# A fused conv, mixture-of-experts and conv block: routing in three parts, and two transposes moved within a block's loop

### What is the reference?

```
x = x + gate(ln(x)) * ln(x)            # covariance pooling, 16 pairs of images
t = tokens(x)                          # 8192 tokens of 64
t = t + moe(ln(t))                     # moe(u) = u + sum_e combine[:, e] * y_e(u)
x = x + conv(ln(x))                    # eight shifted products, joined
t = t + ffn(ln(t))                     # eight experts, weights common to a batch position

# moe, 8 experts, 2 chosen for each token:
probs = softmax(tokens @ router_w.T)
rw, re = top_k(probs, 2); rw = rw / rw.sum(-1)
combine = zeros((N, 8)).at[arange(N)[:, None], re].set(rw)
for e in range(8):
    y = gelu(tokens @ w1[e] + b1[e]) @ w2[e] + b2[e]
    out = out + combine[:, e:e + 1] * y
```

### What was edited?

The routing is cut into three parts: part 0 ends after the step that marks the second highest logits (steps 1 to 9), part 1 is steps 10 to 14, part 2 the last two. Two of the eight statistics move from part 0 to part 1, between its steps. DVE does a block's last product between parts 0 and 1, the aggregation after part 1, and part 2 of the next block's routing only after round 0's product of the present block. On PE the transposes of the tokens of block b+2 and of the combine weights of block b+1 move behind round 1 of block b and round 3 of block b-1. On ACT both copies move behind the gelu of round 1 and `evac_y`, and change places. One wait of `moe_back` asks for one copy more, since that copy now stands behind `evac_y`.

```diff
--- before.py
+++ after.py
@@ -774,22 +774,23 @@
                     moe_stat(ahead, 5)
                     step(7, 6)
                     v.tensor_reduce(mx(1), by_e(tmp), AX.X, ALU.max).then_inc(route_step, 1)
-                    moe_stat(ahead, 6)
                     step(8, 7)
                     wait(dve, route_tanh, b)
                     TT(mx(4), mx(1), mx(0), ALU.subtract).then_inc(route_step, 1)
                     TT(by_e(one2), by_e(tmp), bc(mx(1)), ALU.is_equal).then_inc(route_step, 1)
-                    moe_stat(ahead, 7)
+                if part == 1:
                     step(10, 9)
                     TT(one2, one2, rank[:, :], ALU.mult).then_inc(route_step, 1)
+                    moe_stat(ahead, 6)
                     step(11, 10)
                     v.tensor_reduce(mx(3), by_e(one2), AX.X, ALU.max).then_inc(route_step, 1)
+                    moe_stat(ahead, 7)
                     step(12, 11)
                     TT(by_e(one2), by_e(one2), bc(mx(3)), ALU.is_equal).then_inc(route_step, 1)
                     step(13, 12)
                     TT(diff, one2, one1[:, :], ALU.subtract).then_inc(route_step, 1)
                     TT(both[:, :], one1[:, :], one2, ALU.add).then_inc(route_step, 1)
-                if part == 1:
+                if part == 2:
                     dve.wait_ge(route_tanh, b + 1)
                     step(15, 14)
                     TT(by_e(diff), by_e(diff), bc(mx(5)), ALU.mult).then_inc(route_step, 1)
@@ -982,14 +983,18 @@
             moe_sub(1)
             moe_mult(1)
             gate_rows(1)
-            route(0, 0)
-            route(0, 1)
+            for part in range(3):
+                route(0, part)
             moe_stats(2)
-            route(1, 0)
-            route(1, 1)
+            for part in range(2):
+                route(1, part)
             moe_stats(3)
             for b in range(NB - 1):
+                if b == 0:
+                    route(1, 2)
                 moe_scale(b, 0)
+                if b:
+                    route(b + 1, 2)
                 moe_scale(b, 1)
                 if b == NB - 2:
                     ln_start(0, 0)
@@ -998,11 +1003,11 @@
                     moe_add(b - 1)
                 if b + 2 < NB:
                     route(b + 2, 0, b + 4)
+                moe_scale(b, 3)
+                if b + 2 < NB:
+                    route(b + 2, 1, b + 4)
                 if b + 4 < NB:
                     moe_aggr(b + 4)
-                moe_scale(b, 3)
-                if b + 2 < NB:
-                    route(b + 2, 1)
 
             b = NB - 1
             moe_scale(b, 0)
@@ -1262,15 +1267,15 @@
                 gelu(b, 0)
                 if b == 0:
                     tanh(1)
-                if b + 2 < NB:
-                    evac_x(b + 2)
-                if b + 1 < NB:
-                    c_copy(b + 1)
                 if b == NB - 1:
                     ln_square(0, 0)
                 gelu(b, 1)
                 if b:
                     evac_y(b - 1)
+                if b + 1 < NB:
+                    c_copy(b + 1)
+                if b + 2 < NB:
+                    evac_x(b + 2)
                 gelu(b, 2)
                 if b == NB - 1:
                     ln_square(0, 1)
@@ -1551,7 +1556,7 @@
 
             def moe_back(b):
                 pe.wait_ge(moe_y_copied, b + 1)
-                wait(pe, tok_T_copied, min(b + 3, NB))
+                wait(pe, tok_T_copied, min(b + 4, NB))
                 if b == NB - 1:
                     pe.wait_ge(c_copied, NB)
                 o = bank[7 if b == NB - 1 else 6].rearrange("p (i t c) -> p t i c", i=2, t=T)
@@ -1627,13 +1632,13 @@
                 if b:
                     moe_first(b, 0)
                     moe_second(b - 1, 2)
+                if b:
+                    moe_first(b, 1)
+                    moe_second(b - 1, 3)
                 if b + 2 < NB:
                     moe_x(b + 2)
                 if b + 1 < NB:
                     moe_c(b + 1)
-                if b:
-                    moe_first(b, 1)
-                    moe_second(b - 1, 3)
                 moe_first(b, 2)
                 moe_second(b, 0)
                 if b:
```

### Where does the old version spend its time?

How to read it: one execution, slowest core, us unless ns; L and a number is a source line. 1 busy time by engine, 2 the same in 40 slices (tenths; PEclk the granted TensorE clock), 3 DMA queues, 4 the chain that set the end, 5 groups by cost and what they waited for, 6 DMA issues and landing times.

```text
span 379.7 us, 8730 instructions
## 1 busy us (share of the span) xinstructions
PE 310.3 (82%) x3441; PEld 205.2 (54%) x3441; DVE 247.0 (65%) x701; ACT 158.2 (42%) x293; POOL 150.8 (40%) x156
## 2 busy tenths in 40 slices
PE   0087989984664897889879999998779999999995
PEld 0076979874533575557556565565434444544442
DVE  6968635559687866775678969966342555555653
ACT  1056233331133354544656544555242454445441
POOL 7976215225539858514000237999307200000000
PEclk9998668987566999898999999999676999999999
DMA  7340000000009767796668000000000000000001
GB/s 223 75 94 7 1 1 2 0 2 0 1 5 205 173 171 177 180 218 148 147 170 218 6 2 2 3 3 1 2 0 2 0 29 29 29 30 29 29 2 55
DMA packets 16740, 23.45 MB, mean 62 GB/s; under 512 B 7892, under 2 KB 12540, under 8 KB 16700
## 3 DMA queue, kind: packets, MB, share of 16 engines
q1 hardware_dynamic: 16700, 22.90, 24.0%
HBM read 20.54 MB, written 2.36 MB: 60 GB/s over the span
## 4 chain that ended last, share of the span: by engine, by line
PE 57%; DVE 18%; POOL 11%; issue 8%; ACT 5%; POOLq 0%; DVEq 0%
PE pair L1696 8%; PE pair L1709 8%; PE pair L1684 7%; PE pair L1521 6%; PE pair L1548 5%; PE pair L1595 4%; POOL ln_rstd L594 3%; PE pair L1384 3%; PE pair L1353 3%; PE pair L1374 3%; DVE scaled L812 2%; PE pair L1532 2%; DVE stats L712 2%; POOL rstd L473 2%; ACT pair L1221 1%
## 5 line engine op out<-in xcount | busy, mean ns | idle before, releaser
L1079 DVE SCALAR_TENSOR_TENSOR hid<-pair,neg_shift,YZ 128x512 f32<-128x512 f32 x64 | 45.1, 747 | 40.4 <-PE pair L1696 40.4
L1305 ACT ACTIVATE hid<-pair,bn 128x1024 f32<-128x1024 f32 x32 | 38.6, 1206 | 43.7 <-PE pair L1684 43.5
L1221 ACT ACTIVATE pair<-pair,cols 128x512 f32<-128x512 f32 x64 | 39.6, 657 | 32.8 <-PE pair L1521 32.8
L594 POOL TENSOR_TENSOR ln_rstd<-ln_var,neg_half 128x8 f32<-128x8 f32 x16 | 26.4, 1660 | 49.8 <-DVE ln_var L834 49.8
L1521 PE MATMUL pair<-xs,w1f 64*64 64x256 f32 x512 | 37.4, 412 | 2.5 <-DVE scaled L812 2.4
L1548 PE MATMUL pair<-scaled,w 64*64 64x256 f32 x512 | 37.0, 395 | 0.0
L1709 PE MATMUL pair<-hid,fo 64*64 64x256 f32 x512 | 34.4, 385 | 0.6 <-DVE hid L1079 0.6
L1696 PE MATMUL pair<-hid,f 64*64 64x512 f32 x256 | 34.8, 616 | 0.0
L1684 PE MATMUL pair<-xs_ffn,f1f 64*64 64x512 f32 x256 | 34.2, 606 | 0.0
L1595 PE MATMUL pair<-xp,vconv 64*64 64x256 f32 x512 | 32.4, 401 | 0.0
L1709 PEld LDWEIGHTS pair<-hid,fo 64*64 64x64 f32 x512 | 19.0, 136 | 20.7 <-issue 15.0
(11 more groups left out here) (218 smaller groups left out, 603.6 us busy)
## 6 DMA issues: line engine op xcount, KB each, us to landing
xs_ffn<-c_dram SPq DMA_DIRECT2D x32, 256.0 KB, 5.6
hid<-c_dram SPq DMA_DIRECT2D x32, 256.0 KB, 5.7
out_dram<-x SPq DMA_DIRECT2D x8, 256.0 KB, 2.3
x<-in_x_dram SPq DMA_DIRECT2D x3, 512.0 KB, 7.3
x<-in_x_dram SPq DMA_DIRECT2D x2, 256.0 KB, 2.9
w1f<-in_L_ffn_w_dram SPq DMA_DIRECT2D x2, 128.0 KB
w<-in_L_ffn_w_dram SPq DMA_DIRECT2D x2, 128.0 KB
f1f<-in_L_ffn_W_dram SPq DMA_DIRECT2D x2, 128.0 KB
```

The lines of the kernel that those rows point to most:

```text
L594: g.tensor_tensor(ln_rstd[:, st, b % 2, :], ln_var[:, st, b % 2, :], neg_half[:, 0:T2], ALU.pow).then_inc(ln_rstd_ready[st], 1)
L1079: v.scalar_tensor_tensor(out=hid2[:, n % 2, u, :].rearrange("p (j n) -> p j n", j=2), in0=h, scalar=neg_shift2[:, k, u:u + 1], in1=w, op0= ...
L1221: s.activation(h, h, ACT.Gelu, bias=cols[:, e:e + 1]).then_inc(hidden_gelu, 1)
L1305: s.activation(hid1[:, n % 2, :, :], pair_of("layer1", n)[:, :, :], ACT.Relu, scale=bn1[:, 0, k:k + 1], bias=bn1[:, 1, k:k + 1]).then_inc( ...
```

### How fast was the old version?

| | |
|---|---|
| median of 3 runs | 382.2 us (381.82 to 383.62) |
| the profiled execution: time, span | 381.49 us, 379.7 us |
| PE, PEld busy | 82%, 54% |
| DVE, ACT, POOL busy | 65%, 42%, 40% |
| granted TensorE clock, mean | 0.906 of full |
| mixture of experts | about 104 to 217 us of the span |
| DMA while it runs | 147 to 218 GB/s by slices, near 0 outside it |

### What did the forecast say?

A closed loop over PE, ACT and DVE (12.02 us a block) was the bound; once shortened, the DMA queue's 11.80 decides. Gains of 2.1 and 2.75 give 4.85: 381.5 - 4.9 = 376.6, or 377.3 as median; range 373.5 to 380.8.

### What happened to the run time?

Change in run time: -0.77%.

| | before | after |
|---|---|---|
| median of 20 runs | 383.08 us | 380.87 us |
| the profiled execution: time, span | 381.49, 379.7 | 378.20, 376.4 |
| granted TensorE clock, mean | 0.906 | 0.914 |

The ratio of after to before is 0.9923, with a 95% interval of 0.9896 to 0.995: 2.9 us faster, between 1.9 and 4.0. The medians are 2.2 us apart; they take in the four longest executions of the changed kernel, 382.8 to 384.0 us, which the ratio leaves out. The forecast was 4.9 us. Taken from the 382.2 that the prediction started from, the ratio gives 379.3 us, just inside the forecast's own range (to 379.5); the median of all 20, 380.87, lies just past the upper end of the whole range (380.8).

A forecast was written before the change was run, and what follows sets the result against it.

The forecast's parts named there:

- one of the prediction's own signs of being wrong: SP's first issues of each block's reads standing 12 us or more apart would show the forecast wrong.
- The loop of the engines: Expert stage, PE, ACT and DVE between transposes of `cw`: period from 12.02 to 11.06 us, 11.61 with an aggregation.
- The 1.49 gone: Round 1 of the first layer and round 3 of the second leave the place behind the `cw` transpose: -1.49 us.
- the 0.60 gone: PE's wait for `yTs` before the bias goes, since the second layer's round 3 is done earlier: -0.60 us.
- the 1.13 added: On DVE the product of the next block's round 0 now stands ahead of routing steps 15 and 16: +1.13 us.
- DMA becomes the bound: SP's queue of reads and write sets the expert stage's cycle at mean 11.80 us, above the engines' 11.61 and 11.06.
- The first issue for block 1: SP's first issue of block 1's reads, at 125.67, cannot move, since block 0's reads hold it.
- The products of the last block: Block 7's first issue 2.1 us earlier, its first product 4.7 behind instead of 7.45: together -4.85 us; then 7.48 to the last.
- The signs: Expected after: `cw` wait below 1 us, transposes 11.4 to 12.0 apart, round 0's product waiting for DMA in most blocks.
- That the queue does not bind: Rival, 15%: the write slips in or the cycle is 11.4 or below; gain 8.4 us, 373.8 us.
- That the queue takes nearly all: Rival, 17%: every cycle like the 12.16 (gain 2.7), plus one clock fall of 1.3 in a later stage: 380.8 us.
- The clock as a loss: Rival, 8%: PE idles 2.25 us a period in two places; 12 clock falls at 1.31 make it 8.0 slower, 390.2 us.

The follow-up runs named there:

- the two halves alone: DVE's part of the change, and PE's and ACT's part, each tried alone against the kernel before: 1.0151 (5.8 us slower) and 1.0067 (2.6 us slower).
- half-read kernels: Changed kernel and kernel before, each reading only one expert's weights per round and using them for both; against the kernel before: 0.9746 and 1.0023.
- the half-read kernel: Changed kernel reading only one expert's weights per round and using them for both, against the kernel before: 0.9746, 9.7 us faster.
- the half on PE and ACT: Only the moved transposes and copies, DVE in the order of before, against the kernel before: 1.0067, 2.6 us slower.
- DVE's part alone: Only the routing in three parts and the reordered products on DVE, PE and ACT as before, against the kernel before: 1.0151, 5.8 us slower.

### Why the prediction held, and where its size was off

The mechanism came as forecast: the engines' loop got shorter by about what the rows gave, and the reads then set the pace. The gain was forecast too large, and one of the prediction's own signs of being wrong is there: first issues 12 us or more apart, in four of the six cycles and in the mean.

- *The loop of the engines.* Forecast 11.06 and 11.61, measured 10.91 and 11.43. In the block with an aggregation, transpose to bias took 0.93 in place of 1.10 (in part because the next load starts 0.22 behind the transpose, which was counted with its whole 0.30), bias to product 2.29 in place of 2.14, and steps 9 to 14 with the aggregation 1.74 in place of 1.87. The 1.49 gone, the 0.60 gone and the 1.13 added are all there to some 0.2, and the two halves alone show that the first two bring nothing without DVE's part, which costs the third.
- *DMA becomes the bound.* Shown by the pair of half-read kernels. Its cycle was the term that was mis-sized: 12.06 in place of 11.80, which over six cycles is 1.6 us. The three cycles from which the mean came were few. The writes, forecast 7.0 behind the first issue of the reads, came 7.6 to 9.0 behind it; whether an earlier write would have shortened a cycle, the traces don't tell.
- *The first issue for block 1* "cannot move": it moved with the start of the stage. Counted from block 0's write (112.00 before, 111.31 after) it came 0.66 earlier, which is a gain not forecast and not explained.
- *The products of the last block.* Counted from the same write the first stands 3.38 us earlier, the last 2.81, against the 4.85 forecast for both. The first comes 5.27 behind its reads' first issue in place of 4.7 (0.57), the second waits 0.82 for its own reads, and from the first to the last 8.05 pass in place of 7.48, 0.57 more. The sum 4.85 - 1.6 + 0.66 - 0.57 - 0.57 = 2.8 is what the stage gives, and the ratio says 2.9 for the whole kernel. The two agree more closely than the spread of single executions allows one to claim. What was forecast wrong is thus the size, by the cycle above all.
- *The signs.* Forecast were waits for the reads in most blocks. Beside one in block 0, as before, they are in blocks 3, 4 and 7 only, since the DMAs were ahead at first; the product of round 0, of which the prediction spoke, waits for them in blocks 4 and 7 only, 6.09 and 5.27 behind the first issue in place of 4.7 to 5.2. The wait before the transpose is 0.57, below the 1 us forecast, but 1.94 in block 4's turn, where a product had waited 1.26 for its reads. Behind it the granted clock fell, the only time from 126 us to the end of the stage, and that period was 12.59 long in place of 10.91:

```profile
166.00:168.00 2.00, 0.14 (x2) 0.00 (x0) 1.57 (x3) 0.51 (x1) 2.00 (x2) 1.00 1.02 231
168.00:170.00 2.00, 1.92 (x19) 1.23 (x21) 1.25 (x2) 0.75 (x2) 1.84 (x3) 0.64 1.03 234
```

- *Rivals.* That the queue does not bind has fallen (it would have given 8.4; the half-read kernel gives 9.7). That the queue takes nearly all was the nearest in its queue part: 12.06 a cycle is closer to its 12.16, which leave 2.7 us, than to the forecast's 11.80. Its further fall of the clock in a later stage did not come in the trace: from the last product on both kernels take the same to 0.2 us (166.2 and 166.4). The clock as a loss did not come with the whole change; the half on PE and ACT had one fall more than before. Its condition, an idle PE in each block, is weaker than it looked: with DVE's part alone PE idled for 2.28 to 2.86 us before each of six transposes, more than the 2.25 a period that the prediction counted, and one fall came of it.

### What carries over to other kernels?

Cut the closed loop into its pieces and take what an edit adds and removes from it, then look for the second loop, whose period must be compared with the new one, not with the old: here a gain of 8 us and more, the engines' and what it spares of the clock's falls, was cut to 2.9 by a DMA cycle that had been harmless. Reorderings on several engines can be slower one by one and faster together, so they have to be judged as one. And a small write whose landing gates the next transfers is better issued ahead of the bulk that can wait than behind it (5.9 us in place of 2.9 here); a queue of its own did nothing.

### What did the runs show of the hardware that was not expected?

A write of 32 KB beside 2 MB of reads in flight lands late from another engine's queue too: 4.9 us after its issue in the median there, 3.7 on the reads' own queue, against 1.8 with nothing ahead of it.

How long PE had idled did not decide whether the granted clock fell. It fell behind idle times of 1.80 us (before), 1.94 (changed) and 2.00 (PE's and ACT's part), and not behind five of 2.28 to 2.81 in DVE's part alone, in one execution of each.

And the time of an execution goes with the clock that it is granted, but loosely: of the 20 of the changed kernel, the five with a mean granted clock of 0.913 or more took 376.3 to 378.4 us, the other fifteen 379.1 to 384.0; but the two with the lowest clock, 0.892, took 381.6 and 381.7, less than the three with 0.897. The spread of single executions is larger than the gain measured here, so that two of them can't be compared.
